# The experts' first layer: its fifth pass as pairs of 64-row matmuls in the two row halves of the array

## What was changed

The last of the five passes (low part of the 64 inputs, by the mixed weights) uses 64 rows in place of 128: the rows with the high part of the weights. For the chunks of the first half these are rows 0 to 63, for the chunks of the second half rows 64 to 127, since the mixed weights of the second half are now laid the other way round (a second scale column, `high_rows`, and the masked copy of ScalarE in two pieces of 384 columns). The chunks go in pairs, one of each half: four full passes of one, four of the other, then the two 64-row passes one after the other.

```diff
-            pool.wait_ge(s_pconst, 3)
+            pool.memset(high_rows[:, :], XS).then_inc(s_pconst, 1)
+            pool.wait_ge(s_pconst, 4)
...
+            pool.memset(high_rows[P // 2:P, :], 0.0).then_inc(s_const, 1)
...
-                    act_e.activation(masked[:, :], w1_f[:, x % 2, F:2 * F], ACT.Copy,
-                                     scale=low_rows[:, :]).then_inc(s_ehi, 1)
+                    act_e.activation(masked[:, 0:F // 2], w1_f[:, x % 2, F:F + F // 2], ACT.Copy,
+                                     scale=low_rows[:, :])
+                    act_e.activation(masked[:, F // 2:F], w1_f[:, x % 2, F + F // 2:2 * F], ACT.Copy,
+                                     scale=high_rows[:, :]).then_inc(s_ehi, 1)
...
                     for half in range(2):
                         upto(pe, s_g[half], t - 1)
-                        for f in range(3 * half, 3 * half + 3):
-                            hi, lo, mix = (w1[:, par, n * F + f * P:n * F + (f + 1) * P] for n in range(3))
-                            ins = five(bank[:, 2 * par + half, (f % 3) * P:(f % 3 + 1) * P],
-                                       ((hi, x0h), (lo, x0h), (hi, x0l), (mix, x1h), (mix, x1l)))
-                        ins.then_inc(s_H[half], 1)
+                    for c in range(3):
+                        for half in range(2):
+                            hi, lo, mix = (w1[:, par, n * F + (3 * half + c) * P:n * F + (3 * half + c + 1) * P]
+                                           for n in range(3))
+                            to = bank[:, 2 * par + half, c * P:(c + 1) * P]
+                            pe.matmul(to, hi, x0h, start=True, stop=False)
+                            pe.matmul(to, lo, x0h, start=False, stop=False)
+                            pe.matmul(to, hi, x0l, start=False, stop=False)
+                            pe.matmul(to, mix, x1h, start=False, stop=False)
+                        for half in range(2):
+                            rows = slice(D2 * half, D2 * half + D2)
+                            at = 2 * F + (3 * half + c) * P
+                            ins = pe.matmul(bank[:, 2 * par + half, c * P:(c + 1) * P], w1[rows, par, at:at + P],
+                                            xg_lo[rows, par, P:DX], start=False, stop=True)
+                            if c == 2:
+                                ins.then_inc(s_H[half], 1)
```

More of the change, by code:

```diff
@@ L89, in build @@
         low_rows = sb("low_rows", [P, 1], F32)
+        high_rows = sb("high_rows", [P, 1], F32)
         low_heads_i = sb("low_heads_i", [P, 1], I32)
@@ L267, in build @@
         s_Y, s_yb, s_y = sem("s_Y"), sem("s_yb"), sem("s_y")
-        N_CONST = 9
+        N_CONST = 10
         wide = lambda t: t.rearrange("p t d -> p (t d)")
@@ L355, in _ @@
             pool.memset(low_rows[P // 2:P, :], XS).then_inc(s_const, 1)
-            pool.wait_ge(s_const, 4)
+            pool.memset(high_rows[P // 2:P, :], 0.0).then_inc(s_const, 1)
+            pool.wait_ge(s_const, 5)
             pool.iota(low_heads_i[:, :], pattern=[[0, 1]], base=0, channel_multiplier=1).then_inc(s_const, 1)
@@ L470, in _ @@
             act_e.wait_ge(s_wqkv, 32)
-            act_e.wait_ge(s_const, 5)
+            act_e.wait_ge(s_const, 6)
             act_e.activation(w_hi[:, :], st[:, 0:AC], ACT.Copy, scale=XS).then_inc(s_whi, 1)
@@ L579, in _ @@
             stt = dve.scalar_tensor_tensor
-            dve.wait_ge(s_const, 5)
+            dve.wait_ge(s_const, 6)
             dve.tensor_scalar(low_heads_i[:, :], low_heads_i[:, :], HD, None, ALU.bitwise_and).then_inc(s_r, 1)
@@ L915, in _ @@
         def _(pe):
-            pe.wait_ge(s_const, 5)
+            pe.wait_ge(s_const, 6)
             pe.wait_ge(s_wsplit, 2)
@@ L1132, in _ @@
                     x0h, x1h = xg_hi[:, par, 0:P], xg_hi[:, par, P:DX]
-                    x0l, x1l = xg_lo[:, par, 0:P], xg_lo[:, par, P:DX]
+                    x0l = xg_lo[:, par, 0:P]
                     pe.wait_ge(s_xlo, t + 1)
```

## The program it belongs to

```python
def _ffn(x, W1, b1, W2, b2):                      # 192 -> 768 -> 192
    return jax.nn.gelu(x @ W1 + b1, approximate=False) @ W2 + b2
...
common = _expert_mix(h, route_c, W1c, b1c, W2c, b2c, EC) * scale_c
...
unique = _expert_mix(h, route_u, W1u, b1u, W2u, b2u, EU) * scale_u
out = common + dropped[:, None].astype(h.dtype) * unique
```

## The kernel as it stood

| | |
|---|---|
| time, median of 3 runs | 375.06 us (374.13 to 375.70) |
| the profiled execution's own time | 374.04 us |
| its span in the profile | 372.1 us |
| PE busy | 290.2 us (78%) |
| DVE, ACT, POOL busy | 216.7, 193.4, 215.6 us |
| PE on the chain that ended last | 56% of the span |
| first layer (helper at L927 in the tile loop) | 612 passes with xg_hi, 408 with xg_lo |

### Profiler output for the unedited kernel

How to read it: one execution, slowest core, us unless ns; L and a number is a source line. 1 busy time by engine, 2 the same in 40 slices (tenths; PEclk the granted TensorE clock), 3 DMA queues, 4 the chain that set the end, 5 groups by cost and what they waited for, 6 DMA issues and landing times.

```text
span 372.1 us, 10046 instructions
## 1 busy us (share of the span) xinstructions
PE 290.2 (78%) x3518; PEld 263.1 (71%) x3518; DVE 216.7 (58%) x609; ACT 193.4 (52%) x584; POOL 215.6 (58%) x327
## 2 busy tenths in 40 slices
PE   0016999799798798999751089999699899999970
PEld 0016878588587687888531089999699899999960
DVE  0825677578477657755447657778966534435420
ACT  1211687487577668778721044445467454545510
POOL 4577767777777777621150254665666576665431
PEclk9997899899899989999975569999999999999995
DMA  6270011512131523020316031333266223433000
GB/s 182 35 243 13 12 23 23 185 38 91 35 101 38 162 61 100 28 88 27 105 57 250 14 86 26 54 56 52 41 148 146 42 45 51 58 56 42 2 0 0
DMA packets 17664, 26.21 MB, mean 70 GB/s; under 512 B 4400, under 2 KB 14096, under 8 KB 17616
## 3 DMA queue, kind: packets, MB, share of 16 engines
q0 software_dynamic: 8832, 8.28, 14.4%
q1 hardware_dynamic: 8784, 17.29, 14.4%
HBM read 19.65 MB, written 7.01 MB: 72 GB/s over the span
## 4 chain that ended last, share of the span: by engine, by line
PE 56%; POOL 15%; DVE 11%; issue 8%; ACT 3%; DMA 3%; SPq 0%; DVEq 0%; POOLq 0%; ACTq 0%
PE bank L927 20%; PE bank L1149 17%; PE bank L1002 5%; POOL we L375 4%; PE bank L921 3%; POOL xn L394 3%; PE bank L947 3%; POOL rstd L387 2%; PE bank L993 2%; ACT probs L496 2%; PE bank L922 2%; POOL we L373 2%; POOL we L370 1%; DVE k_sb L657 1%; DVE stage L805 1%
## 5 line engine op out<-in xcount | busy, mean ns | idle before, releaser
L452 POOL DMA_INDIRECT out<-y,idx_out x34 | 55.6, 1635 | 52.0 <-DVE y L880 49.4
L1149 PE MATMUL bank<-e,stage 128*128 x408 | 73.8, 331 | 0.8 <-DVE yb L876 0.8
L569 ACT ACTIVATE stage<-bank,b_sb 128x128 f32<-128x128 f32 x204 | 56.9, 368 | 26.3 <-PE bank L927 26.3
L1149 PEld LDWEIGHTS bank<-e,stage 128*128 128x128 f32 x408 | 65.5, 190 | 1.0 <-issue 1.0
L927 PE MATMUL bank<-xg_hi,w 128*128 128x128 f16 x612 | 62.3, 222 | 0.0
L927 PE MATMUL bank<-xg_lo,w 128*128 128x128 f16 x408 | 60.2, 222 | 0.0
L496 ACT ACTIVATE probs<-bank,negmax 128x128 f32<-128x128 f32 x192 | 53.2, 388 | 9.6 <-DVE negmax L620 9.5
L927 PEld LDWEIGHTS bank<-xg_hi,w 128*128 128x128 f16 x612 | 53.0, 100 | 0.4
L440 POOL DMA_INDIRECT xg<-xrows,idx_in x34 | 35.7, 1051 | 26.6 <-DVE idx_in L818 16.6
L876 DVE TENSOR_TENSOR yb<-bank,b_sb 128x192 f32<-128x192 f32 x34 | 12.2, 358 | 53.2 <-PE bank L1149 48.5
L620 DVE TENSOR_REDUCE negmax<-bank 128x3 f32<-128x384 f32 x64 | 31.2, 550 | 20.3 <-PE bank L947 20.3
(11 more groups left out here) (200 smaller groups left out, 681.6 us busy)
## 6 DMA issues: line engine op xcount, KB each, us to landing
w_f<-in_wexp SPq DMA_DIRECT2D x8, 768.0 KB, 4.5
e<-in_wexp SPq DMA_DIRECT2D x8, 576.0 KB, 4.7
xrows<-xn SPq DMA_DIRECT2D x16, 128.0 KB, 1.7
out<-h SPq DMA_DIRECT2D x16, 96.0 KB, 1.6
stage<-in_wqkvp SPq DMA_DIRECT2D x2, 576.0 KB, 5.3
b_sb<-in_b SPq DMA_DIRECT2D x1, 768.0 KB, 4.5
xg<-xrows,idx_in POOLq DMA_INDIRECT x34, 3.1
out<-y,idx_out POOLq DMA_INDIRECT x34, 3.6
```

The source lines that it names most:

```text
L452: pool.indirect_dma_start(out=out, out_offset=bass.IndirectOffsetOnAxis(ap=idx_out[:, o:o + 1], axis=0), in_=y[:, o % YB, :], in_offset=No ...
L569: ins = act_e.activation(act[:, par, f * P:(f + 1) * P], bank[:, 2 * par + half, (f % 3) * P:(f % 3 + 1) * P], ACT.Gelu, bias=b1_sb[:, ds( ...
L1149: ins = pe.matmul(to, act[:, 1 - par, c * P:(c + 1) * P], wide(e_2[:, ds(found[o], 1), c * D:(c + 1) * D]), start=(c == 0), stop=(c == FC ...
```

## A guess before measuring

TensorE was taken to bound the tile loop: +0.17 us a pair over 102 pairs gives +17 us, less some 1.5 us hidden under routing and perhaps cheaper fp16 changes, so +14 us: 389 us, range 377 to 395.

## On the chip

Slower: a run takes 4.3% more time than it did.

The kernel became slower: 391.3 us, the median of 6 runs (390.43 to 392.00), against 375.19 us for the kernel before; the ratio is 1.0429, 95% interval 1.0401 to 1.0458. The profiled execution took 391.25 us, with a span of 389.3 us, 17.2 us longer than before.

A forecast was written before the change was run, and what follows sets the result against it.

The forecast's parts named there:

- TensorE is the chain in the tile loop: Experts' tile loop: waits go through TensorE alone, tiles 3.90 us apart, so its issue counts in nearly all 34 tiles.
- The two halves of a pair overlap: First layer's 64-row pairs: two row groups likely overlap, saving at best 0.17 us a tile, 5.7 us in all.
- Three changes of shape in the attention part: Three changes in fp32 rows, next pass 0.07 us ahead of modelled end, not 0.17: about 0.095 us per change.
- +0.17 us a pair: First layer, between full passes: 0.15 + 0.04 + 0.15 = 0.34 us in place of 0.17; 102 pairs give +17 us.
- some 1.5 us under VectorE's routing: About three tiles, where VectorE's routing ends the chain, were to hide some 1.5 us of the added time.
- perhaps cheaper in fp16: Tile loop's changes of shape may cost less in fp16 than in the fp32 rows read, so +14 us was taken.
- The late Gelu: Gelu of the first half in the tile loop starts some 0.8 us later, inside ScalarE's slack.
- The other side: Tile loop: 64-row weights load ahead, no gap, pairs overlap; whole 5.7 us comes back, about 369.5 us; faster 0.14.

## Looking back

### Why the prediction was right

The prediction was 389 us, range 377 to 395, with 0.80 on slower; measured were 391.3 us. The main cause of the 16.1 us is that the array changes shape six times a tile: each change between 128-row and 64-row passes costs about 0.095 us of TensorE's time (0.15 us from one pass to the next in place of 0.056 us), on an engine that is the chain of nearly the whole tile loop. With the six 64-row passes of a tile grouped, two changes a tile in place of six, the kernel took 378.22 us; with the fifth pass on 128 rows again and everything else of the change kept, 376.0 us, which the interval doesn't tell from the kernel before. That a change of tiling mode drains the engine is what the Trainium skill says in "TensorEngine Tiling (Array Packing)", Key Properties; these traces agree, with 0.15 us between the starts. The weights of a pass behind a change don't load some 0.05 us ahead of it, as they do between full passes: load and pass start within 0.01 us of each other. Whether the passes in flight or this load makes the gap stays open; that it goes with the number of changes is what the runs show.

- *TensorE is the chain in the tile loop, so its issue counts in nearly all 34 tiles.* Right. Tiles went from 3.90 us to 4.40 us apart. 32 of the 34 first layers lie on the chain that ended last, and 32 x 0.50 = 16.0 us, where 16.1 us were measured.
- *The two halves of a pair overlap and save one pass time.* Right: the two passes of a pair start some 0.01 us apart. With both passes of a pair on the same 64 rows the second started 0.055 us after the first, and the kernel took 397.96 us, 6.7 us more than with the two halves (some 5 us of it by tiles 4.56 us apart in place of 4.40). The gain that the change was able to have is there, and it is smaller than what surrounds it. The prediction had taken 0.04 us between the two passes, too much by 0.03.
- *Three changes of shape in the attention part show the price, about 0.095 us each.* Right, and this carried the sum. They were fp32 passes of another length, but the distance there, a start some 0.07 us ahead of the modelled end of the pass before, held here too: full passes last 0.22 us, and the pair starts 0.15 us after the last of them.
- *+0.17 us a pair, 17 us in all; less some 1.5 us under VectorE's routing, and perhaps cheaper in fp16: +14 us.* The pair measured +0.15 us, and the second layer behind the third pair 0.04 us more, which the sum didn't have; together 0.50 us a tile. Under the routing two first layers were hidden in place of three: they cost some 1.0 us of TensorE, and that stretch grew by 0.2 us. The discount for fp16, the 1.5 us between 15.5 and 14, was the term that was mis-sized: fp16 changes cost the same 0.095 us, so the sum without it was nearer to the 16.1 us. How near is in part luck, since the errors offset each other: each pair was taken 0.02 us too dear and the second layer 0.04 us a tile too cheap, and the profiled execution lost some 1.3 us behind the routing to a lower clock, which no term of the sum has.
- *The late Gelu lies in ScalarE's slack.* Right: its wait for the first layer rose from 26.3 to 63.4 us. With the late Gelu kept and the fifth pass on 128 rows that wait was still 50.8 us, and the kernel took 376.0 us, nothing lost that the interval shows. The largest new wait of the profile was not what cost the time.
- *The other side: weights load ahead, no gap, 369.5 us.* It didn't happen: the weights of a pair load with it and not ahead, and the next pass comes 0.15 us after the last. No way was found to have the pairs without the changes; with one group a tile the kernel is still slower than before by 0.7 to 1.2%.

### What to carry to other kernels

Count the changes of shape that a row-tiled matmul brings into a stream of full ones: here each cost 0.095 us, nearly two full 128-column passes of 0.056 us, while a pair of overlapping 64-row passes saved less than one. By these runs, half-array passes would pay only in longer groups. With two changes a tile the kernel took 381.8 us with one pair in the group and 378.2 us with three: two more pairs gave 3.6 us over 34 tiles, about 0.05 us a pair. Three pairs were still 3.2 us short, so between four and five pairs a group would break even (an estimate from these two runs; no run had more than three). The price is to be read ahead of time wherever a kernel already changes shape: look at the starts of the passes there, since the busy time hides the gap.

### What the runs showed of the hardware

Behind VectorE's second routing (inside the tile loop), TensorE's clock differed between the profiled executions. In the kernel before it stayed at its higher level, and the second layer there took 2.01 us. In a window of the kernel before, the granted clock is the third column from the end:

```profile
267.00:271.00 4.00, 4.00 (x51) 3.97 (x48) 2.97 (x11) 1.66 (x6) 2.62 (x2) 1.00 0.42 63
```

The same columns of the kernel after:

```profile
257.00:271.00 14.00, 12.01 (x134) 10.66 (x133) 11.43 (x39) 7.14 (x23) 8.65 (x6) 1.00 0.28 42
271.00:275.00 4.00, 4.00 (x45) 3.29 (x42) 3.06 (x10) 0.96 (x4) 2.53 (x2) 0.67 0.41 78
275.00:279.00 4.00, 4.00 (x42) 3.52 (x40) 1.80 (x5) 1.82 (x5) 0.38 (x2) 0.91 0.66 215
```

In the kernel after, the clock fell from 2.4 to 1.2 GHz between 272 and 276 us (0.67 over the window from 271 to 275 us), and the second layer in that stretch took 3.10 us on the chain, where those of the tiles behind it took 2.15 us. The fall cost about 1.3 us of the 17.2 us between the two profiled spans (13.0 us behind the routing, where 23 tiles account for 11.7 us).

The wait of TensorE ahead of the routing's matmul doesn't order the executions. It was 3.0 us in the kernel before, where the clock stayed high, and 2.0 us in the kernel after, where it fell. The clock fell too in the profiled executions of all four edits, and for longest with both passes of a pair on the same 64 rows, where the wait was the shortest, 1.7 us, and that second layer took 4.14 us. With the fifth pass on 128 rows again the clock was 0.57 in the window from 267 to 271 us, so the 64-row passes aren't needed for it. The five that fell have the new order of the passes in common, but each kernel has one profile, and why the clock falls was not tried.
